# Two routed expert layers and two attentions on one core: spreading the gate products and the roots, and starting each expert layer with the first part's blocks

**Profile.** How to read it: one execution, slowest core, us unless ns; L and a number is a source line. 1 busy time by engine, 2 the same in 40 slices (tenths; PEclk the granted TensorE clock), 3 DMA queues, 4 the chain that set the end, 5 groups by cost and what they waited for, 6 DMA issues and landing times.

```text
span 1395.8 us, 36283 instructions
## 1 busy us (share of the span) xinstructions
PE 1149.7 (82%) x10747; PEld 874.2 (63%) x10747; DVE 1033.6 (74%) x2750; ACT 886.4 (64%) x2080; POOL 809.7 (58%) x1161
## 2 busy tenths in 40 slices
PE   3877777787677877758998958999999998587997
PEld 2444444444344744428998836778777776487997
DVE  2999999999899599976664536778788665364554
ACT  2999999999879599854554414454544444244554
POOL 5444444434736467303777436787876888347775
PEclk8999999999989799989999958999999998698999
DMA  4989743433423264405765725333333433155663
GB/s 101 228 221 241 164 68 68 68 68 68 69 46 81 49 147 86 83 24 180 233 221 175 219 73 159 102 113 118 116 103 104 116 111 93 60 172 190 201 223 127
DMA packets 183508, 177.56 MB, mean 127 GB/s; under 512 B 24939, under 2 KB 150152, under 8 KB 182992
## 3 DMA queue, kind: packets, MB, share of 16 engines
q1 hardware_dynamic: 151680, 116.37, 34.4%
q10 hardware_dynamic: 22608, 41.29, 8.6%
q0 software_dynamic: 9088, 18.25, 4.5%
HBM read 79.69 MB, written 56.84 MB: 98 GB/s over the span
## 4 chain that ended last, share of the span: by engine, by line
PE 42%; ACT 15%; issue 15%; POOL 12%; DVE 12%; DMA 1%; DVEq 1%; SPq 1%; ACTq 0%; POOLq 0%
PE bank L1082 10%; PE bank L1092 10%; ACT a_ex L835 7%; ACT a_neg L828 4%; DVE a_qphi L910 4%; POOL r_fac L1364 4%; PE bank L652 3%; PE bank L694 2%; PE bank L1419 2%; DVE a_kphi L910 2%; POOL r_parts L1360 1%; PE bank L681 1%; PE bank L1520 1%; PE bank L1074 1%; ACT a_kvT L815 1%
## 5 line engine op out<-in xcount | busy, mean ns | idle before, releaser
L835 ACT ACTIVATE a_ex<-a_neg 128x512 f32<-128x512 f32 x512 | 305.7, 630 | 2.2 <-DVE a_neg L896 2.1
L1118 ACT ACTIVATE f_hT<-bank,wc 128x128 f32<-128x128 f32 x624 | 178.4, 369 | 165.3 <-PE bank L1082 141.5
L828 ACT ACTIVATE a_neg<-bank 128x512 f32<-128x512 f32 x288 | 172.8, 600 | 48.0 <-PE bank L652 41.5
L896 DVE TENSOR_SCALAR a_neg<-bank 128x512 f32<-128x512 f32 x224 | 153.0, 683 | 33.9 <-PE bank L652 16.0
L553 POOL TENSOR_TENSOR a_rest<-a_qk,a_parts 128x512 f32<-128x512 f32 x32 | 37.1, 1160 | 242.3 <-ACT a_parts L804 242.3
L237 POOL DMA_INDIRECT xdisp<-row,posi x128 | 125.8, 983 | 86.9 <-DVE posi L321 51.2
L910 DVE SCALAR_TENSOR_TENSOR a_kphi<-bank,a_ex 128x512 f32<-128x512 f32 x256 | 169.1, 682 | 8.4 <-ACT a_ex L835 6.9
L1092 PE MATMUL bank<-w2s,f_hT 128*128 x1248 | 173.6, 283 | 1.6 <-ACT f_hT L1118 1.1
L1082 PE MATMUL bank<-f_xT,wc 128*128 128x128 f32 x1248 | 172.3, 283 | 2.7 <-issue 2.3
L910 DVE SCALAR_TENSOR_TENSOR a_qphi<-bank,a_ex 128x512 f32<-128x512 f32 x256 | 171.3, 680 | 0.3 <-ACT a_ex L835 0.3
L652 PE MATMUL bank<-a_pstk,a_stk 96*128 96x256 bf16 x512 | 98.4, 286 | 86.5 <-DVE a_qphi L910 53.3
(11 more groups left out here) (210 smaller groups left out, 2628.9 us busy)
## 6 DMA issues: line engine op xcount, KB each, us to landing
wc<-w1b ACTq DMA_DIRECT2D x156, 258.0 KB
a_stk<-a_bounce SPq DMA_DIRECT2D x192, 128.0 KB, 4.6
r_stk<-r_bounce SPq DMA_DIRECT2D x384, 64.0 KB
a_bounce<-a_parts SPq DMA_DIRECT2D x32, 384.0 KB, 2.3
r_bounce<-r_parts SPq DMA_DIRECT2D x96, 128.0 KB, 1.7
xdisp<-zrow SPq DMA_DIRECT2D x26, 429.0 KB, 8.1
xb<-xdisp SPq DMA_DIRECT2D x156, 71.5 KB
row<-xres SPq DMA_DIRECT2D x8, 568.0 KB, 7.4
```

The source lines that it names most:

```text
L828: nc.scalar.activation(neg[:, s % 4, :], RING[s % 4][:], ACT.Relu, scale=-1.0).then_inc(neg_act, 1)
L835: nc.scalar.activation(ex[:, s % 4, :], neg[:, s % 4, :], ACT.Exp, scale=-1.0 if s % 2 == 0 or s == 9 else 1.0).then_inc(expd, 1)
L896: nc.vector.tensor_scalar_min(neg[:, s % 4, :], RING[s % 4][:], 0.0).then_inc(neg_dve, 1)
L1118: nc.scalar.activation(hT[:, j % 4, k * P:(k + 1) * P], bank[2 + j % 2][:, k * P:(k + 1) * P], ACT.Gelu, bias=wc[:, j % WB, HID + k:HID + ...
```

**Starting point.**

| what | value |
|---|---|
| median of 3 runs | 1391.72 us |
| the profiled execution, its span | 1397.58 us, 1395.8 us |
| busy share of the span | PE 82%, DVE 74%, ACT 64%, POOL 58% |
| linear attention | to about 619 us |
| first expert layer | about 619 to 795 us |
| second expert layer | about 1203 us to the end |
| an ordinary attention round, 425 to 442 us | 17.0 us: DVE busy 16.52, ACT 16.34, PE 13.46, POOL 9.90 |
| 619 to 627 us | PE busy 0.59 of 8.00 us, granted clock 0.50 |
| 640 to 700 us, blocks under way | 60.0 us: PE busy 55.68, DVE 40.47, ACT 31.70, POOL 39.36 |

**Reference program.**

```
x: (32, 256, 128)                      # 8192 tokens of 128
x = x + attn_a(layernorm(x))           # linear attention, 16 heads of 8, 128 random features, elu + 1
x = x + ffn(layernorm(x))              # below
x = x + attn_b(layernorm(x))           # retention, 8 heads
x = x + ffn(layernorm(x))              # the same weights again

def ffn(x):                            # top-1 of 8 experts, hidden 512
    logits = (x @ wg_red.T) @ wg_unit.T
    gates = softmax(logits)
    idx, score = argmax(gates), max(gates)
    for e in range(8):
        h = gelu(x @ w1[e] + b1[e])
        out += (idx == e) * (h @ w2[e] + b2[e])
    return out * score
```

**Change tried.** Six edits. `choose` makes its priority mask in one instruction where it took two. The 32 products of w2T and G are made four at a time in rounds 22 to 29, in the bank of the values and the attention output, and ACT copies each four out (VectorE copied all of them before); the load of w1 over w2T comes after the last four. `route.root` runs in rounds 6, 10, 14, ... of the attention, for which GpSimd's loop is written out. `counts` in the attention moves one step, to the other bank. In both expert layers `logits` and `choose` of the second part move from ahead of the blocks to steps 1 and 2, and the rest of the routing to steps 4 to 9. ScalarE's `exponentials` follow the third block's gelu.

```diff
 def choose(self, dve, k):
-        nc.vector.tensor_scalar(t2, t1, 0.0, None, ALU.is_equal).then_inc(self.shifted, 1)
+        nc.vector.scalar_tensor_tensor(t2, t1, 0.0, moe["prio"]..., ALU.is_equal, ALU.mult).then_inc(self.shifted, 1)
...
-        self.then(dve, nc.vector.tensor_tensor(t2, t2, moe["prio"]..., ALU.mult))
 # linear attention
-    LINEAR = BT_BANK[:, 0:E * HC * E]
+    LINEAR = AT_BANK[:, 0:HC * E]
...
-                if known(b) and b in (ROUTE_AT, ROUTE_AT + 1):
-                    for g in (2 * (b - ROUTE_AT), 2 * (b - ROUTE_AT) + 1):
-                        route.root(pool, g)
+                if b >= 6 and b % 4 == 2:
+                    route.root(pool, (b - 6) // 4)
...
-                    if s == 10 and known(b) and b == ROUTE_AT + 5:
-                        pe.wait_ge(an_done, 2 * b)
+                    if s == 9 and known(b) and ROUTE_AT + 4 <= b < ROUTE_AT + 4 + E:
+                        e = b - ROUTE_AT - 4
+                        pe.wait_ge(at_sb, 2 * b)
                         pe.wait_ge(bulk["w"], BULK_W)
-                        for i in range(E * HC):
-                            last = nc.tensor.matmul(LINEAR[:, i * E:(i + 1) * E], moe["w2T"][:, i * P:(i + 1) * P], moe["G"][:],
+                        for k in range(HC):
+                            last = nc.tensor.matmul(LINEAR[:, k * E:(k + 1) * E], moe["w2T"][:, (HC * e + k) * P:...], moe["G"][:],
...
+                    if s == 10 and known(b) and ROUTE_AT + 4 <= b < ROUTE_AT + 4 + E:
+                        e = b - ROUTE_AT - 4
+                        act.wait_ge(mix_ps, e + 2)
+                        nc.scalar.copy(moe["w2s"][:, HC * e:HC * (e + 1), D:LW], LINEAR...).then_inc(mixed, 1)
...
-                    if known(b) and b == ROUTE_AT + 5 and s == 12:
-                        dve.wait_ge(mix_ps, 2)
-                        nc.vector.tensor_copy(moe["w2s"][:, :, D:LW], LINEAR...).then_inc(mixed, 1)
 # expert layer
-                if j == BASE + 2:
+                if j == BASE + 5:
                     route.counts(pe, 1, TOTALS, RANKS)
...
-            route.exponentials(act, 1)
             for j in range(BASE, END):
                 gelu(j)
+                if j == BASE + 2:
+                    route.exponentials(act, 1)
...
             def routing(i):
-                if i == 0:
+                if i == 1:
+                    route.logits(dve, 1)
+                if i == 2:
+                    route.choose(dve, 1)
+                if i == 4:
                     route.scores(dve, 1)
-                if i == 3:
+                if i == 5:
                     route.take_counts(dve, 1, TOTALS, RANKS)
-                if i == 4:
+                if i == 6:
                     route.running(dve, 1)
-                if i == 6:
+                if i == 7:
                     route.places(dve, 1)
-                if i == 8:
+                if i == 9:
                     route.block_map(dve, 1)
...
-            route.logits(dve, 1)
-            route.choose(dve, 1)
             dve.wait_ge(route.mapped, route.part(0) + 1)
             normalise(BASE)
```

More of the change, by code:

```diff
@@ L273, in choose @@
         dve.wait_ge(self.shifted, 2 * self.part(k) + 1)
-        nc.vector.tensor_scalar(t2, t1, 0.0, None, ALU.is_equal).then_inc(self.shifted, 1)
+        nc.vector.scalar_tensor_tensor(t2, t1, 0.0, moe["prio"][:, None, :].to_broadcast([P, n, E]), ALU.is_equal,
+                                       ALU.mult).then_inc(self.shifted, 1)
         dve.wait_ge(self.shifted, 2 * self.part(k) + 2)
-        self.then(dve, nc.vector.tensor_tensor(t2, t2, moe["prio"][:, None, :].to_broadcast([P, n, E]), ALU.mult))
         self.then(dve, nc.vector.reduce_max(m, t2, AX))
@@ L444, in linear_attention @@
     ROUTE_AT = 18
-    LINEAR = BT_BANK[:, 0:E * HC * E]
-    TOTALS = BT_BANK[:, 0:route.count[0] * E]
-    RANKS = BT_BANK[:, route.count[0] * E:2 * route.count[0] * E]
+    LINEAR = AT_BANK[:, 0:HC * E]
+    TOTALS = AT_BANK[:, 0:route.count[0] * E]
+    RANKS = AT_BANK[:, route.count[0] * E:2 * route.count[0] * E]
     S = lambda n: sem(f"a_{n}")
@@ L533, in _ @@
                     stack(part + 2, part % 2, part // 2 + 2)
-            with sp.Fori(4, 14) as i:
+            with sp.Fori(4, NB // 2) as i:
                 stack(2 * i, 0, i + 1)
                 stack(2 * i + 1, 1, i + 1)
-            sp.wait_ge(mix_ps, 2)
+            sp.wait_ge(mix_ps, 1 + E)
             load_bulk(sp, ap, buf, moe, bulk, 7)
-            with sp.Fori(14, NB // 2) as i:
-                stack(2 * i, 0, i + 1)
-                stack(2 * i + 1, 1, i + 1)
         @block.gpsimd
@@ L599, in body @@
                     route.scatter(pool, 0, 4 * (b - ROUTE_AT - 3), 4)
-                if known(b) and b in (ROUTE_AT + 5, ROUTE_AT + 9, ROUTE_AT + 13):
-                    route.root(pool, (b - ROUTE_AT - 5) // 4 + 4)
             pool.wait_ge(ld, 64)
@@ L612, in _ @@
             gate_columns(0, 0)
-            rounds(pool, body)
+            for b in range(NB):
+                body(b, b % 2)
             route.root(pool, 7)
@@ L636, in values @@
                     pe.wait_ge(at_sb, 2 * (b - 2))
+                if known(b) and b == ROUTE_AT + 4:
+                    pe.wait_ge(route.read, 2)
+                if known(b) and ROUTE_AT + 6 <= b < ROUTE_AT + 6 + E:
+                    pe.wait_ge(mixed, b - ROUTE_AT - 1)
                 for t in range(TPB):
@@ L675, in kv_transposes @@
                     pe.wait_ge(an_done, 2 * b)
[L676 to L679, removed]
                 for g in range(4):
@@ L738, in body @@
                         back_transposes(b - 1, 1)
-                    if s == 10 and known(b) and b == ROUTE_AT + 2:
-                        pe.wait_ge(an_done, 2 * b)
+                    if s == 9 and known(b) and b == ROUTE_AT + 2:
+                        pe.wait_ge(at_sb, 2 * b)
                         route.counts(pe, 0, TOTALS, RANKS)
-                    if s == 10 and known(b) and b == ROUTE_AT + 5:
-                        pe.wait_ge(an_done, 2 * b)
+                    if s == 9 and known(b) and ROUTE_AT + 4 <= b < ROUTE_AT + 4 + E:
+                        e = b - ROUTE_AT - 4
+                        pe.wait_ge(at_sb, 2 * b)
                         pe.wait_ge(bulk["w"], BULK_W)
-                        for i in range(E * HC):
-                            last = nc.tensor.matmul(LINEAR[:, i * E:(i + 1) * E], moe["w2T"][:, i * P:(i + 1) * P], moe["G"][:],
-                                                    start=True, stop=True)
+                        for k in range(HC):
+                            last = nc.tensor.matmul(LINEAR[:, k * E:(k + 1) * E], moe["w2T"][:, (HC * e + k) * P:(HC * e + k + 1) * P],
+                                                    moe["G"][:], start=True, stop=True)
                         last.then_inc(mix_ps, 1)
@@ L858, in body @@
                         copy_anT(b - 1)
+                    if s == 10 and known(b) and ROUTE_AT + 4 <= b < ROUTE_AT + 4 + E:
+                        e = b - ROUTE_AT - 4
+                        act.wait_ge(mix_ps, e + 2)
+                        nc.scalar.copy(moe["w2s"][:, HC * e:HC * (e + 1), D:LW],
+                                       LINEAR.rearrange("p (i e) -> p i e", e=E)).then_inc(mixed, 1)
                     if s == 12:
@@ L966, in body @@
                         route.choose(dve, 0)
-                    if known(b) and b == ROUTE_AT + 2 and s == 11:
+                    if known(b) and b == ROUTE_AT + 2 and s == 10:
                         route.take_counts(dve, 0, TOTALS, RANKS)
@@ L976, in body @@
                         route.block_map(dve, 0)
-                    if known(b) and b == ROUTE_AT + 5 and s == 12:
-                        dve.wait_ge(mix_ps, 2)
-                        nc.vector.tensor_copy(moe["w2s"][:, :, D:LW], LINEAR.rearrange("p (i e) -> p i e", e=E)).then_inc(mixed, 1)
             nc.vector.memset(kvS[:], 0.0).then_inc(an_step, 1)
```

**Forecast.** VectorE and ScalarE were taken to set the attention stage's pace, TensorE (not alone) the expert layers'. Savings of 9 + 3 + 4 + 6 = 22 us gave 1370 us, between 1360 and 1382.

**Effect.** The edit saved 0.84% of the run time.

The changed kernel took 1383.12 us (median of 8 runs, 1377.04 to 1388.38); the kernel before took 1394.18 us in 8 runs beside it. The ratio is 0.9916, 95% interval 0.9896 to 0.9936: faster, by about 11 us, where 22 us were forecast; the time lies just outside the forecast range of 1360 to 1382 us.

A forecast was written before the change was run, and what follows sets the result against it.

The forecast's parts named there:

- The other half of the forecast: Attention stage: spreading the 32 products of w2T and G saves about 9 us, earlier roots about 3 us.
- 0.6 us a round for four spread products: Attention rounds: of 1.6 us of products, 0.6 us lands on the path with ScalarE's extra copy, 5 us in eight rounds.
- The cost of the one piece: Attention stage: 32 products stand on the chain as one 12.82 us piece; with waits around it, spreading saves about 9 us.
- ScalarE's copy, which the 0.6 us included: Attention rounds: ScalarE's extra copy, counted within the 0.6 us a round put on the path.
- Roots: First part's logits, held 3.5 us by GpSimd's roots: making these rounds earlier in GpSimd's idle time saves about 3 us.
- Expert layers, forecast 4 and 6 us: Earlier first blocks and places save 4 us in the first layer, 6 us in the second; the rest returns as waits.
- The rival: Each four products delays the feature ring beyond the piece's 12.8 us in all, places come later: about 1400 us; slower, chance 0.03.

**Why the prediction was half right.**

**The main cause.** The change made the kernel about 11 us faster (1394.18 to 1383.12 us) because both expert layers start with blocks that are ready, and the places of the second part's tokens, whose steps stand between the blocks, then come 4.7 and 5.5 us sooner; with the old order put back into the expert layers the kernel took 1392.14 us, so that order is worth 9.0 us. The other half of the forecast, 12 us from the attention stage, hardly came: rounds 22 to 29, over which the 32 products of w2T and G were spread, took 152.6 us, and 151.6 us in the kernel before with the products in one piece. With the same products moved to the round's last step they took 136.8 us, and the whole kernel 1367.20 us.

**The step that failed: 0.6 us a round for four spread products.** The prediction held that TensorE is idle 3.5 us in a round and so can take most of 1.6 us of products. It put 0.6 us of them on the path, 5 us in eight rounds. That was the mis-sized term: against the same products at the round's end it measured 1.97 us a round (15.8 us in eight), and 1.65 us in the execution with the expert layers in the old order, whose attention stage is the same. So it gave back nearly all of the 14.8 us that the one piece had cost (its round took 31.9 us instead of 17.1), or a little more. Idle time of the engine in the round says nothing of idle time at the step. At the step that the change chose, the next feature products (the attention's random features, which ScalarE and VectorE work on) stand behind the four of w2T and G, and ScalarE, which is idle 0.7 us in a 17.1 us round, waited 0.68 us for them. The idle time stands elsewhere: at the round's end, where TensorE waited about 1.0 us for VectorE in each round; there the same work was free.

**What the 1.97 us are made of.** A round with four products at the chosen step and the clock at full level throughout took 17.97 to 17.98 us, in the changed kernel, with the expert layers in the old order, and with four more products at the round's end that nobody reads: 0.87 us more than 17.10. Of this the wait for the delayed feature products is 0.78 us and ScalarE's copy 0.08 us; behind the copy no further delay builds up in such a round, so the next products into the same bank, which wait for that copy, cost nothing on the path. The 0.87 us are 7.0 us in eight rounds. The other 8.8 us stand in the seven rounds in which the granted clock fell to 1.2 GHz for a few us; with the products in one piece it stayed at 2.4 GHz in the six rounds behind the piece. These seven rounds took 0.8 to 2.0 us longer than 17.97, 1.26 us in the mean. A fall cost 1.24 and 1.25 us in two rounds that had no products (18.34 against 17.10 us, 18.43 against 17.18). So the falls are enough to explain the 8.8 us; why they come with the products at this step is not shown. The page "TensorE: Matmul & The Clock Gate" of the Trainium skill, section "A second HAM failure mode: psum-queue depth-cycling", tells of a kernel in which TensorE pauses briefly between groups of products so often that its clock swings between the two levels. The trace agrees that it swings, seven times in eight rounds. That the pause at a round's end is what lets it fall was not borne out: with that pause filled the clock still fell in five of eight rounds.

**The cost of the one piece** (put at about 14 us: 9 us to be saved and 5 us to be paid again) was right: it cost 14.8 us.

**ScalarE's copy, which the 0.6 us included**, costs 0.08 us a round: with the products left out and the copies kept, a round took 17.18 us.

**Roots (GpSimd's means and inverse roots, made rounds earlier), forecast 3 us: about right.** The first part's logits follow the last statistics at once where they had waited 3.5 us for GpSimd, and that round is 3.0 us shorter (27.57 to 24.54 us); the shorter `choose` and the moved `counts` have a part in this that no run separates.

**What else the attention stage lost.** The attention stage as a whole ended only 0.7 us sooner in the profiled executions (618.57 to 617.87 us). Rounds 30 and 31 took 37.4 us instead of 35.3, at a granted clock of 0.83 instead of 0.95, and 37.4 to 38.1 us in all six executions with the changed attention stage, also with the products in one piece. So the spread isn't the cause of these 2.1 us; there is only one profile of the kernel before, and what is the cause stays open.

**Expert layers, forecast 4 and 6 us: about right, and for the reason given.** The prediction held that the waits later in each layer hang on GpSimd's chain, which begins with the places, so that a head start counts only as far as the places come sooner. They came 4.7 and 5.5 us sooner after the last statistics (28.5 to 23.8 us, 30.7 to 25.2 us). In the first layer the logits begin no sooner (3.5 us after the last statistics before, 4.0 us now, both times behind the last root), but the blocks start while VectorE waits for that root, and the later routing steps, which stand between the blocks, come with them. The first result of the first layer was gained by 7.8 us, but once block 48 was reached 4.2 us of it were left: the block that reuses the output ring waits for GpSimd's chain (it scatters the second part's rows and only then sends out finished blocks), and that wait grew from 6.6 to 8.6 us; with the old order put back it was 6.6 us again. So the time follows the places, not the first block. From the last statistics to the last block's result the first layer took 182.7 us in both executions with the old order and 178.0 to 181.0 us in four with the new one, about 3.5 us less in the mean; the second took 183.9 and 185.9 us with the old order and 177.8 to 182.0 us with the new one, about 5 us less. In the profiled run of the changed kernel alone the gain at the second layer's end was 2.8 us: from the places to the last block's result it took 152.9 us before and 155.6 in the changed kernel, but 153.7 and 156.5 us in two other kernels with the same expert layers, so it varies by this much with the same order. The retention stage between the two layers was 3.5 us shorter in that run; it varied between 394 and 404 us in kernels with the same code there, so these 3.5 us say nothing of the change.

**The rival** (slower, at 1400 us, if spreading cost more than the one piece and the places came later) had its first half come true in the profiled run, by 1.0 us; the places came earlier and carried the result.

**What to carry to other kernels.**

Before spreading work into an engine's idle time, find in the timeline at which step the engine is idle, and put the work behind the last instruction that another engine is waiting for: the same 32 products, in eight rounds, cost 15.8 us at one step and nothing at another. Where a later wait hangs on a slow chain, a head start counts only as far as that chain's own start moves. And a large piece on the path is not a sure gain when spread; price the spread by the delay to the next consumer, and look at the granted clock of the rounds that get it.

**What the runs showed of the hardware that was not expected.**

The granted clock of TensorE was at 1.00 all through most ordinary rounds (six of six after the one piece; one round far ahead of it had 0.91), but fell once in seven of eight rounds in which four small products of 1.06 us in all were added in mid-round, in six of eight in a second execution with the same attention stage, and not at all when the same products were added at the round's end. With the products left out and the copies kept it fell in one of eight. TensorE's busy time in a round was higher with the products than without (14.28 against 13.57 us at full clock). In the last 4.0 us of a round TensorE is busy 2.24 us in the changed kernel, 2.73 us in the kernel before and 3.52 us with the products at the end, but with that stretch of the changed kernel filled the clock still fell in five rounds, hardly less often than in the two executions without the filler, which had seven and six falls. What makes the clock fall here stays open.
